# Windowed attention in a transformer tower on one core: the work inside an attention tile reordered, q rotated one tile ahead

## What was changed

On PE, the transposition of x for the tile after next moves from the second quarter to the first, the V product from the first to the second, the q and k products from the last to the third, and the projection from the third to the last. ACT's copies move with them, and both inversions: that of the tile before's second half from the second quarter to the first, that of this tile's first half ahead of the projection's copy. DVE exchanges q and k before it normalises in the last quarter. POOL rotates q of the tile after next at the end of a tile (and q of tile 1 ahead of the loop), and k of the next tile in the first quarter; the rotations stood in the first two quarters before. The waits that guard bank X0 follow the new order.

```diff
--- before.py
+++ after.py
@@ -561,23 +561,24 @@
                         weighted(t - 1, 1 - par, GROUPS_T - 1)
                     if kind == "drain" and gq == 0:
                         turn_experts(range(3))
-                    if v_next and gq == 0:
-                        at_least(pe, S.copied, t * 2 + 4)
-                        v_product(t + 1, 1 - par, m.bank[X0])
-                    if ahead and gq == 1:
+                    if ahead and gq == 0:
                         at_least(pe, S.copied, t * 2 + 4)
                         turn_x(t + 2, par, m.bank[X1])
-                    if prev and gq == 2:
-                        if v_next:
+                    if v_next and gq == 1:
+                        at_least(pe, S.copied, t * 2 + 4)
+                        at_least(pe, S.h, t - 1)
+                        v_product(t + 1, 1 - par, m.bank[X0])
+                    if ahead and gq == 2:
+                        pe.wait_ge(S.v_copied, t * 2 + 4)
+                        qk_product(t + 2, par)
+                    if prev and gq == 3:
+                        if ahead:
+                            at_least(pe, S.copied, t * 2 + 6)
+                        elif v_next:
                             at_least(pe, S.v_copied, t * 2 + 4)
                         else:
                             at_least(pe, S.h, t - 1)
                         project(t - 1)
-                    if ahead and gq == 3:
-                        if isinstance(t, int) and t == 0:
-                            pe.wait_ge(S.v_copied, 4)
-                        at_least(pe, S.h, t)
-                        qk_product(t + 2, par)
                 if kind == "drain":
                     turn_experts(range(3, len(fours)))
 
@@ -639,11 +640,11 @@
                         normalise(t - 1, 1)
                     if now and gq == 2:
                         spread(t, 0)
-                    if now and gq == 3:
-                        normalise(t, 0)
                     if ahead and gq == 3:
                         for n in range(2):
                             exchange(t + 2, n)
+                    if now and gq == 3:
+                        normalise(t, 0)
                     if kind == "drain" and gq == 1:
                         for g, (l, e) in enumerate(fours):
                             dve.wait_ge(S.turned, g + 1)
@@ -699,22 +700,22 @@
                 for gq in range(GROUPS_T):
                     if now:
                         exponentials(t, gq)
-                    if v_next and gq == 0:
+                    if prev and gq == 0:
+                        invert(t - 1, 1)
+                    if ahead and gq == 0:
+                        place_x(t + 2, par, m.bank[X1])
+                    if v_next and gq == 1:
                         v_copy(t + 1, 1 - par, m.bank[X0])
-                    if prev and gq == 1:
-                        invert(t - 1, 1)
-                    if ahead and gq == 1:
-                        place_x(t + 2, par, m.bank[X1])
-                    if prev and gq == 2:
+                    if ahead and gq == 2:
+                        for n in range(2):
+                            qk_copy(t + 2, n)
+                    if now and gq == 3:
+                        invert(t, 0)
+                    if prev and gq == 3:
                         at_least(act, S.proj, t)
                         act.activation(m.h[:, bass.ds(t * WIN - WIN, WIN), :].rearrange("p i (w j) -> p w i j", j=WIN),
                                        m.bank[X0].rearrange("p (w i j) -> p w i j", w=WIN, j=WIN),
                                        ACT.Identity, bias=m.dvec[:, D_PROJ:D_PROJ + 1]).then_inc(S.h, 1)
-                    if now and gq == 3:
-                        invert(t, 0)
-                    if ahead and gq == 3:
-                        for n in range(2):
-                            qk_copy(t + 2, n)
 
             act.preload_act_table_set("natural_log_exp_and_others")
             place_x(0, 0, m.bank[X1])
@@ -760,15 +761,18 @@
                 for gq in range(GROUPS_T):
                     if now and gq < 2:
                         mask(t, par, gq + 2)
-                    if v_next and gq < 2:
-                        rotate(t + 1, 1 - par, gq)
+                    if v_next and gq == 0:
+                        rotate(t + 1, 1 - par, 1)
                     if v_next and gq >= 2:
                         mask(t + 1, 1 - par, gq - 2)
+                    if ahead and gq == 3:
+                        rotate(t + 2, par, 0)
 
             for n in range(2):
                 rotate(0, 0, n)
             for gq in range(2):
                 mask(0, 0, gq)
+            rotate(1, 1, 0)
             over_tiles(pool, tile)
 
         @block.sync
```

## The computation

```python
xw  = windows_8x8(x)                              # (windows, 64 positions, 64 features)
q, k, v = heads(xw @ qkv_w.T + qkv_b)             # 8 heads of 8
q, k = rope2(q), rope2(k)                         # x*cos + swapped(x)*sin, by row and column
attn = softmax(q * hd**-0.5 @ k.T)
out  = (attn @ v) @ proj_w.T + proj_b
h = out
h = h + recurrent(layernorm(h)); h = h + routed_ffn(layernorm(h))
```

## The kernel as it stood

| | |
|---|---|
| time, median of 3 | 917.57 us (916.88 to 919.3) |
| profiled execution's own time | 918.57 us |
| its span | 916.8 us |
| PE busy | 821.3 us (90%) |
| ACT busy | 547.2 us (60%) |
| DVE busy | 502.9 us (55%) |
| POOL busy | 211.9 us (23%) |
| mean granted clock of PE | 0.968 |

### One profiled run, no edit

The page is one execution under the profiler, slowest core; times in us unless marked ns, Lnnn a source line. Parts: engine busy times, 40 slices in busy tenths (PEclk is TensorE's granted clock), DMA queues, the critical chain, the costliest instruction groups (busy, mean ns, idle before and its releaser), DMA issues. The chain is left out here.

```text
span 916.8 us, 20511 instructions
## 1 busy us (share of the span) xinstructions
PE 821.3 (90%) x7078; PEld 532.0 (58%) x7078; DVE 502.9 (55%) x757; ACT 547.2 (60%) x991; POOL 211.9 (23%) x231
## 2 busy tenths in 40 slices
PE   2698899898987897999989989999899899899998
PEld 1466565565655533988844449888444344555554
DVE  3488888788887498100048860000588599243344
ACT  1356566565664498766658877666588556433332
POOL 0867767677671000000000000000000000212210
PEclk9799999999999899999989989999899899999999
DMA  2510101001000000000000000000000000010001
GB/s 57 149 26 14 24 11 23 11 11 23 0 1 2 1 0 1 0 1 0 0 1 0 0 0 1 0 0 0 1 1 0 0 0 1 0 35 34 34 34 46
DMA packets 26126, 12.51 MB, mean 14 GB/s; under 512 B 19325, under 2 KB 24939, under 8 KB 26091
## 3 DMA queue, kind: packets, MB, share of 16 engines
q1 hardware_dynamic: 25946, 11.58, 4.7%
q10 hardware_dynamic: 144, 0.46, 0.2%
HBM read 7.84 MB, written 4.19 MB: 13 GB/s over the span
## 5 line engine op out<-in xcount | busy, mean ns | idle before, releaser
L1283 POOL COPY big<-experts 128x258 f32 x64 | 26.0, 406 | 591.8 <-issue 513.2
L974 PE MATMUL bank<-big,wt 128*128 (+1 forms) x704 | 139.3, 281 | 5.0 <-DVE ring L946 5.0
L686 ACT ACTIVATE big<-bank 128x1024 f32<-128x1024 f32 x64 | 65.6, 1025 | 85.7 <-PE bank L507 85.7
L974 PEld LDWEIGHTS bank<-big,wt 128*128 128x128 f32 x704 | 109.8, 197 | 6.3 <-DVE ring L946 6.3
L968 PE MATMUL bank<-big,wt 128*128 (+1 forms) x504 | 108.4, 297 | 0.9
L951 DVE TENSOR_TENSOR ring<-big,entry 128x128 f32<-128x128 f32 x4 | 1.2, 292 | 191.3 <-ACT big L1007 191.0
L497 PE MATMUL bank<-big 32*64 32x256 f32 x1024 | 71.4, 394 | 29.4 <-POOL big L737 26.3
L608 DVE TENSOR_REDUCE big<-bank 128x16 f32<-128x1024 f32 x64 | 77.7, 1214 | 23.8 <-PE bank L497 23.8
L968 PEld LDWEIGHTS bank<-big,wt 128*128 128x128 f32 x504 | 75.7, 190 | 20.2 <-issue 11.8
L611 DVE TENSOR_TENSOR big<-bank,big 128x1024 f32<-128x1024 f32 x64 | 78.4, 1225 | 3.9
L791 PE MATMUL bank<-halves,mean_r 128*128 128x512 f32 x192 | 75.0, 472 | 4.4 <-DVE halves L1133 2.9
(11 more groups left out here) (134 smaller groups left out, 1505.7 us busy)
## 6 DMA issues: line engine op xcount, KB each, us to landing
big<-in_x SPq DMA_DIRECT2D x32, 128.0 KB, 2.3
out<-big SPq DMA_DIRECT2D x32, 128.0 KB, 1.7
const<-in_consts ACTq DMA_DIRECT2D x1, 450.0 KB, 3.8
wt<-in_L_tok_qkv_w SPq DMA_DIRECT2D x16, 2.0 KB
wt<-in_L_tok_qkv_w SPq DMA_DIRECT2D x4, 32.0 KB
wt<-in_L_attn_A_W SPq DMA_DIRECT2D x1, 128.0 KB
wt<-in_L_attn_B_W SPq DMA_DIRECT2D x1, 128.0 KB
wt<-in_L_attn_C_W SPq DMA_DIRECT2D x1, 128.0 KB
```

The costliest lines, as they stand in the source:

```text
L686: act.activation(probs_t[:, gq % 2].rearrange("p a c n -> p a (c n)"), m.psum[:, 2 * (gq % 2):2 * (gq % 2) + 2, :], ACT.Exp).then_inc(S.ex ...
L974: pe.matmul(bank[g][par], w_b, x, start=True, stop=False)
```

## Expected

The prediction took a 16.25 us attention loop through PE, VectorE and GpSimd as the bound; it would become 18.55 us, 2.3 more a tile, 14 times, +32 us: 917.6 + 32 = 949 us, range 941 to 956.

## Timing with the edit

Change in run time: +4.1%.

| | before | after |
|---|---|---|
| time, median | 917.98 us (4 runs, 916.88 to 919.3) | 956.47 us (4 runs, 954.66 to 956.71) |
| ratio after / before | | 1.0414, 95% interval 1.0395 to 1.0434 |
| profiled execution's own time / its span | 918.57 / 916.8 us | 956.32 / 954.6 us |
| PE, ACT, DVE, POOL busy | 821.3, 547.2, 502.9, 211.9 us | 841.2, 548.4, 501.2, 211.1 us |
| mean granted clock of PE | 0.968 | 0.942 |

What follows compares the result with a forecast made beforehand.

Steps and rivals of the forecast that it cites:

- The main cause: GpSimd's order in attention: both rotations of q and k would precede the fourth mask, lengthening the loop; slower, chance 0.94.
- What bounded the kernel before: Attention stage: a loop through PE, VectorE and GpSimd, not one engine's work, repeats every 16.25 us.
- Exchanging q and k before the normalise takes 1.35 us out of the loop: Attention loop: q rotation can start 0.85 us after VectorE's shift, taking out 1.35 us.
- The terms of the new loop: Attention tile: 3.73, 0.85, 4.96, 4.08 and 1.28 make 14.90 us to fourth scores; next first scores at 18.55 us.
- PE and VectorE gain only idle time: Attention stage: the longer loop would add only idle time on these engines, with no further cost counted.
- The sum: Attention: 2.3 us more a tile, 14 times, +32 us; last one -1.0, first tile about +1; 949 us in all.
- the last turn: End of the attention loop: the last of 14 increases of 2.3 us lacks the q and k products, -1.0 us.
- The other side: If late masks did not hold VectorE and PE up: 15.9 us loop, 0.4 saved a tile, 912 us; faster, chance 0.04.

## Looking back

### Why the prediction was right in its cause and 7.5 us short in its size

**The main cause, forecast and shown.** GpSimd makes, for each of a tile's four quarters, a masked k without which TensorE cannot make that quarter's scores. Rotating q one tile ahead put both rotations in front of the fourth mask, and one in front of the third, in GpSimd's fixed order. The fourth scores wait for the fourth mask, and in TensorE's fixed order the next tile's first scores come behind them; from those follow the shift on VectorE, the exchange of neighbouring features that the rotation needs, and GpSimd's next rotation. That closed loop went from 16.25 to 18.15 us a tile at full clock, and the fall of TensorE's clock behind the new waits added about 0.55 us a tile on average. With GpSimd's order alone put back in the changed kernel it took 907.1 us instead of 956.5; with GpSimd's new order alone in the kernel before, 978.0 instead of 918.4. Making only the third mask ahead of the rotation took just that mask's 1.0 us out of each tile at full clock (18.15 to 17.14).

**What bounded the kernel before: right.** The prediction said that the tile time was a loop over TensorE, VectorE and GpSimd, and not the work of one of them. GpSimd was 11.6 us busy in a tile of 16.25, yet its order, at equal work (11.5 us a tile), moved the whole by 49 us.

**Exchanging q and k before the normalise takes 1.35 us out of the loop: about right.** From first scores to the q rotation took 5.93 us before and 4.47 after, 1.46 less.

**The terms of the new loop: 0.4 us too large.** The prediction had 18.55 us a tile. Measured, at full clock: 4.47 from first scores to the q rotation (said 4.58), 4.96 for q rotation and third mask (said 4.96), 3.88 for the k rotation (said 4.08, which held a wait of 0.16 from the old order), 1.19 from the start of the fourth mask to the fourth scores (said 1.28), 3.65 to the next first scores (said 3.65). Over the 14 tiles of the forecast's sum that is 5.6 us less.

**The step that failed: "PE and VectorE gain only idle time".** Idle time on TensorE was not free. It waits 2.69 us for the third mask in every tile after the first two, and in three tiles of four its granted clock over the tile was 0.91 or 0.83. In the slowest tile the scores right behind that wait, which take 1.09 us at full clock, took 1.98, at half the rate (granted clock 0.50 from 172.83 to 175.83 us, which is the 1.2 GHz level of its two); in the other two kinds they took 1.91 to 1.96 and 1.14 to 1.16. These products lie on the loop, so their delay is the tile's delay: the fourth scores started 4.88, 5.21, 6.56 and 5.34 us after the third, and the tiles took 18.1, 18.5, 19.8 and 18.6 us in turn. The thirteen tiles took 243.0 us; at 18.15 they would take 236.0, so about 7 us are the clock's. With two useless products put into that wait the clock stood at 1.00 in every tile, all tiles but the first took 18.0 to 18.1 us, and the kernel 950.9 us.

The Trainium skill, page "TensorE: Matmul & The Clock Gate", section "What's actually happening", describes the array's clock as gated to half by default, with activity opening the gate. By that rule filling the wait with work should restore the clock; the trace agrees, at 1.00 in the loop's windows with filler and 0.83 to 0.91 in three of four without.

**The sum.** Counted by spans, the increase is 37.8 us: the order over thirteen tiles 25 (1.9 each), the clock 7, the entry into the loop 1.1, the last turn and the drain 2.7, the rest of the kernel 1.9. That rest, which no edit touched, took 613.5 to 615.9 us over the seven profiles, so its 1.9 us cannot be told from run to run variation. Forecast was 32, all of it order. Without the clock the measured sum is about 31, and that it comes so near is in part luck: the thirteen turns came out about 5 us smaller than forecast, the last turn and the rest of the kernel together 3 us larger. With the clock's 7 us the result, 956.5 us, stands at the very edge of the forecast's 941 to 956.

**The other side.** The prediction gave 912 us for the case that the late masks hold nothing up. It did not come true because they do: the third and the fourth scores wait for them, 2.69 and 1.09 us in a tile at full clock. It is near what the rest of the change would give by itself: 907.1 us.

**What the rest of the change brings.** With GpSimd's old order the new order on the other engines takes 15.14 us a tile, 1.1 less than before. TensorE is then busy 14.39 of 15.14 us. With GpSimd's new order it takes 1.5 us out of a tile, from 19.6 to 18.15 at full clock, and the stretch from first scores to the q rotation, where the exchange moved, shrank by as much (5.93 to 4.47 us). Which of the pieces moved on TensorE, ScalarE and VectorE bring the 1.1 us was not tried.

### What to carry to other kernels

Work moved "ahead" on an in-order engine is moved in front of something: list what it now precedes and ask when each of those is needed, even on an engine that idles a third of the tile. Add up the loop from one tile's event to the same event of the next, across engines, once for each order; that sum gave 18.55 us for the new order here, and 18.15 was measured. And where the new order leaves TensorE waiting, look at its granted clock too: waits of 2.7 us made the products behind them run at half rate here, on the very path that was waiting.

### What the runs showed of the hardware

- In the changed kernel TensorE waited 2.7 us once a tile of 18 us, and its granted clock over the tile was 0.91, 0.83, 0.91 and 1.00 in turn, a sequence that repeated through the loop. With the third mask made first, waits of 2.6 to 2.8 us left the clock at 1.00 in nine tiles and went with 0.91 in the last four. In the kernel before, with a wait of at most 1.40 us for a mask once in 16.25 us, it stood at 1.00 in all thirteen tiles. With GpSimd's new order alone, waits of 3.5 to 3.6 us went with 0.83 in every tile.
- The effect varies from run to run where it is marginal: the same kernel (third mask first) took 941.7 to 953.1 us, in step with its mean granted clock of 0.961 to 0.944. In the one of these runs whose tiles were recorded, a tile took 17.0 to 17.3 us wherever the clock was 1.00.
- Adding 1.95 us of useless products a tile made a kernel 5.6 us faster; adding nearly twice as much to the same wait, and one more ahead of the fourth scores, made it 13.2 us slower. The room for such filler is no more than the wait itself, 2.69 us here.
